# New order lists for the five engines of an adaLN block, from the turns of VectorE and GpSimd

**Profiler page.** One profiled execution on the slowest core, in us unless ns is written; L12 is line 12 of the kernel. 1 busy time (PEld: TensorE's weight loads), 2 busy tenths in 40 slices (PEclk: granted clock), 3 DMA queues, 4 the chain that ended last, 5 costly groups with the idle time before them and its releaser, 6 DMA issues. The chain is left out here.

```text
span 285.5 us, 4777 instructions; the slowest of 8 cores (278.3 to 285.5 us)
## 1 busy us (share of the span) xinstructions
PE 245.9 (86%) x1482; PEld 215.6 (76%) x1482; DVE 240.5 (84%) x498; ACT 139.5 (49%) x242; POOL 210.3 (74%) x237
## 2 busy tenths in 40 slices
...
DMA packets 3488, 10.36 MB, mean 36 GB/s; under 512 B 644, under 2 KB 900, under 8 KB 3208
## 3 DMA queue, kind: packets, MB, share of 16 engines
...
## 5 line engine op out<-in xcount | busy, mean ns | idle before, releaser
L1292 PE MATMUL bank<-wgu_hi,tailT_hi 128*128 128x352 f32 x128 | 43.0, 336 | 5.4 <-issue 3.4
L1292 PE MATMUL bank<-wgu_lo,tailT_hi 128*128 128x352 f32 x128 | 41.6, 325 | 0.0
L1292 PE MATMUL bank<-wgu_hi,tailT_lo 128*128 128x352 f32 x128 | 41.5, 324 | 0.0
L1292 PEld LDWEIGHTS bank<-wgu_hi,tailT_hi 128*128 128x128 f32 x128 | 24.3, 190 | 8.1 <-issue 4.8
L668 POOL TENSOR_TENSOR hq_v<-hh,hq_r 128x704 f32<-128x704 f32 (+1 forms) x17 | 23.7, 1391 | 8.2 <-DVE hq_r L1245 8.2
L677 POOL TENSOR_TENSOR hq<-hq_t,hq_ds 128x704 f32<-128x704 f32 (+1 forms) x17 | 22.7, 1335 | 8.6 <-DVE hq_t L1259 8.6
L537 POOL TENSOR_TENSOR rstd<-ve,half_neg 128x2 f32<-128x2 f32 (+1 forms) x20 | 17.9, 895 | 12.8 <-DVE ve L922 12.3
L879 ACT ACTIVATE sg<-bank 128x352 f32<-128x352 f32 x32 | 14.8, 464 | 22.7 <-PE bank L1292 22.5
L870 ACT ACTIVATE tailT_hi<-bank 128x512 fp32r<-128x512 f32 (+1 forms) x18 | 9.9, 549 | 31.9 <-PE bank L1532 25.0
L1292 PEld LDWEIGHTS bank<-wgu_lo,tailT_hi 128*128 128x128 f32 x128 | 24.2, 189 | 0.0
L1292 PEld LDWEIGHTS bank<-wgu_hi,tailT_lo 128*128 128x128 f32 x128 | 24.2, 189 | 0.0
...
## 6 DMA issues: line engine op xcount, KB each, us to landing
...
```

The source lines that it names most:

```text
L1292: last = pe.matmul(out_, a, w, start=n == 0, stop=n == len(pairs) - 1)
```

**Old kernel.**

- time, median of 3 runs: 286.16 us (285.98 to 286.32)
- profiled execution, slowest core: span 285.5 us
- spans of the 8 cores: 278.3 to 285.5 us
- TensorE (PE) busy: 245.9 us, 86%
- VectorE (DVE) busy: 240.5 us, 84%
- GpSimd (POOL) busy: 210.3 us, 74%
- ScalarE (ACT) busy: 139.5 us, 49%
- chain that ended last: 5% issue, 4% DVE, 3% PE, 2% POOL

**Reference program.**

```python
mod = (_silu(c) @ wmod).reshape(32, 6, 1, 256)          # sa, ca, ga, sb, cb, gb
h = _layernorm(x) * (1 + ca) + sa                       # x: (32, 512, 256)
x = x + ga * attn(h)
h = _layernorm(x) * (1 + cb) + sb
x = x + gb * ffn(h)

def attn(x):                                            # 16 heads of 16
    q, k, v = (split(( x @ W + b) @ W2 + b2) for each)
    q, k = elu(q) + 1, elu(k) + 1
    S = einsum('bhld,bhle->bhde', k, q)
    out = einsum('bhmd,bhde->bhme', v, S) / ((q * k).sum(-1) + 1e-6)[..., None]
    y = x + out @ Wo + bo
    return gamma * (y - mean) * rsqrt(var + 1e-3) + beta

def fp4(x):                                             # blocks of 16 of the last dim
    scale = max(max(abs(x)) / 6, 1e-12)
    return nearest(x / scale, [0, .5, 1, 1.5, 2, 3, 4, 6], with sign) * scale

def ffn(x):                                             # 256 -> 704 -> 256
    return fp4(silu(fp4(x) @ fp4(Wg).T) * (fp4(x) @ fp4(Wu).T)) @ fp4(Wd).T
```

**Change tried.** The strings of `ORDER` are replaced: the same steps in another order for each of the five engines. No step, no wait and no instruction is changed. In the weights' part `w_fill:0:0` on GpSimd and `w_step:0:0 w_grid:0:0` on VectorE come earlier, while `w_grid:0:1`, `w_grid:0:3` and the steps that turn the weights (`w_turn`) come later against the attention of batches 0 and 1. In the middle, single steps change places with their neighbours; in the last stage the sequence for each tile stays nearly what it was. A cut of the diff:

```diff
--- before.py
+++ after.py
@@ -35,131 +35,124 @@
 ORDER = {
     "sync": """
-        shift:0:3 shift:1:3 residual:0:1 shift:2:3 residual:0:3 residual:1:1 residual:1:3 residual:2:1
-        residual:2:3 residual:3:1 residual:3:2 residual:3:3""",
+        shift:0:3 shift:1:3 shift:2:3 residual:0:3 residual:0:1 residual:1:3 residual:1:1 residual:2:1 residual:2:3
+        residual:3:2 residual:3:1 residual:3:3""",
     "gpsimd": """
-        w_fit:0:0 stats:0:0 w_fit:0:1 w_fit:0:2 set_rows set_wo project_qk:0:0 project_qk:0:1 w_fit:0:3
-        project_qk:0:2 project_qk:0:3 w_fill:0:0 w_fill:0:1 shift:0:0 shift:0:1 shift:0:2 shift:0:3 w_fill:0:2
-        w_fill:0:3 stats:1:0 y_stats:0:0 y_norm:0:0 y_stats:0:1 x1_stats:0:0 y_norm:0:1 project_qk:1:0
-        project_qk:1:1 modulate:0:0 project_qk:1:2 project_qk:1:3 modulate:0:1 x_fit:0:0 shift:1:0 shift:1:1
-        shift:1:2 x_fill:0:0 shift:1:3 x_fit:0:1 x1_stats:0:1 x_fill:0:1 modulate:0:2 modulate:0:3 stats:2:0
...
-        modulate:3:3 h_fill:2:3.- x_fit:3:3 residual:2:0 h_fit:3:0.- x_fill:3:3 residual:2:1 h_fill:3:0.-
-        residual:2:2 h_fit:3:1.- residual:2:3 h_fill:3:1.- h_fit:3:2.- h_fill:3:2.- h_fit:3:3.0 h_fit:3:3.1
-        residual:3:0 residual:3:1 h_fill:3:3.0 h_fill:3:3.1 residual:3:2 residual:3:3""",
+        w_fit:0:0 w_fill:0:0 stats:0:0 w_fit:0:1 set_wo set_rows w_fit:0:2 project_qk:0:0 project_qk:0:1 w_fit:0:3
+        project_qk:0:2 project_qk:0:3 shift:0:0 shift:0:1 shift:0:2 shift:0:3 w_fill:0:1 w_fill:0:2 stats:1:0 w_fill:0:3
+        y_stats:0:0 y_stats:0:1 y_norm:0:0 y_norm:0:1 project_qk:1:0 project_qk:1:1 x1_stats:0:0 project_qk:1:2
+        modulate:0:0 project_qk:1:3 modulate:0:1 x_fit:0:0 shift:1:0 shift:1:1 shift:1:2 shift:1:3 x_fill:0:0 x_fit:0:1
+        x1_stats:0:1 x_fill:0:1 modulate:0:2 stats:2:0 modulate:0:3 x_fit:0:2 h_fit:0:0.- y_stats:1:0 y_norm:1:0
...
+        h_fill:2:3.- residual:2:0 h_fit:3:0.- x_fit:3:3 h_fill:3:0.- x_fill:3:3 h_fit:3:1.- residual:2:1 h_fill:3:1.-
+        residual:2:2 h_fit:3:2.- residual:2:3 h_fill:3:2.- residual:3:0 h_fit:3:3.0 h_fit:3:3.1 h_fill:3:3.0
+        h_fill:3:3.1 residual:3:1 residual:3:2 residual:3:3""",
     "scalar": """
...
     "vector": """
-        set_c w_max:0:0 w_scale:0:0 set_sa w_invert:0:0 stats:0:0 w_step:0:0 set_qk stats_means:0:0
-        stats_join:0:0 w_max:0:1 w_grid:0:0 w_scale:0:1 w_invert:0:1 set_qk_row w_max:0:2 split_qk_row turn_h:0:0
-        w_scale:0:2 w_max:0:3 split_qk_row_low w_scale:0:3 w_invert:0:2 set_gates w_invert:0:3 w_step:0:1
-        project_qk:0:0 project_qk:0:1 set_rows project_qk:0:2 w_grid:0:1 project_qk:0:3 sum_heads:0:1 set_v
-        split_rows sum_heads:0:3 set_bv guard_qk:0:0 states:0:0 invert_qk:0:0 w_step:0:2 w_step:0:3
-        fold_v_low:0:0 fold_v:0:0 w_grid:0:2 w_grid:0:3 attend:0:0 attend:0:1 attend_low:0:0 attend_low:0:1
-        stats:1:0 stats_means:1:0 stats_join:1:0 w_turn:0:0 y_stats:0:0 y_means:0:0 y_join:0:0 w_turn:0:1
...
-        states:3:0 h_step:1:2.- gate_up:1:3.1 h_grid:1:2.- h_max:1:3.- h_scale:1:3.- fold_v_low:3:0
-        h_invert:1:3.- x_step:2:1 x_grid:2:1 turn_hidden:1:2 fold_v:3:0 residual:1:0 h_step:1:3.- h_grid:1:3.-
-        turn_tail:1.2:2.0 attend:3:0 attend:3:1 x_max:2:3 attend_low:3:0 gate_up:2:0.0 x_scale:2:3 attend_low:3:1
-        residual:1:1 turn_hidden:1:3 gate_up:2:0.1 x_invert:2:3 h_max:2:0.- h_scale:2:0.- h_invert:2:0.-
...
+        set_c w_max:0:0 w_scale:0:0 w_invert:0:0 set_sa w_step:0:0 w_grid:0:0 stats:0:0 stats_means:0:0 set_qk
+        stats_join:0:0 w_max:0:1 w_scale:0:1 w_invert:0:1 set_qk_row split_qk_row split_qk_row_low w_step:0:1 turn_h:0:0
+        w_max:0:2 w_scale:0:2 set_gates set_rows w_invert:0:2 project_qk:0:0 w_max:0:3 project_qk:0:1 w_scale:0:3
+        w_invert:0:3 split_rows set_v sum_heads:0:1 project_qk:0:2 project_qk:0:3 w_step:0:2 set_bv states:0:0
+        sum_heads:0:3 fold_v:0:0 guard_qk:0:0 invert_qk:0:0 fold_v_low:0:0 w_step:0:3 w_grid:0:1 w_grid:0:2 stats:1:0
+        attend:0:0 stats_means:1:0 attend:0:1 attend_low:0:0 attend_low:0:1 stats_join:1:0 w_turn:0:0 w_grid:0:3
+        y_stats:0:0 y_means:0:0 y_stats:0:1 y_join:0:0 y_means:0:1 y_join:0:1 turn_h:1:0 w_turn:0:1 x1_stats:0:0
+        x1_means:0:0 project_qk:1:0 x1_join:0:0 project_qk:1:1 x1_stats:0:1 project_qk:1:2 sum_heads:1:1 w_turn:0:2
...
+        gate_up:1:2.0 turn_hidden:1:1 x1_join:2:1 sum_heads:3:3 gate_up:1:2.1 guard_qk:3:0 h_max:1:2.- states:3:0
+        h_scale:1:2.- h_invert:1:2.- turn_tail:1.1:1.3 x_max:2:1 x_scale:2:1 fold_v_low:3:0 x_invert:2:1 fold_v:3:0
+        invert_qk:3:0 gate_up:1:3.0 h_step:1:2.- h_grid:1:2.- gate_up:1:3.1 h_max:1:3.- x_step:2:1 residual:1:0
+        h_scale:1:3.- x_grid:2:1 turn_hidden:1:2 h_invert:1:3.- attend:3:0 x_max:2:3 attend:3:1 attend_low:3:0
+        turn_tail:1.2:2.0 x_scale:2:3 h_step:1:3.- x_invert:2:3 h_grid:1:3.- gate_up:2:0.0 attend_low:3:1 residual:1:1
+        gate_up:2:0.1 h_max:2:0.- h_scale:2:0.- h_invert:2:0.- x_step:2:3 turn_hidden:1:3 x_grid:2:3 y_stats:3:0
...
+        h_step:3:1.- gate_up:3:2.0 h_grid:3:1.- residual:2:3 gate_up:3:2.1 h_max:3:2.- h_scale:3:2.- h_invert:3:2.-
+        turn_tail:3.1:3.3 turn_hidden:3:1 residual:3:0 h_step:3:2.- h_grid:3:2.- gate_up:3:3.0 h_max:3:3.0 h_scale:3:3.0
+        gate_up:3:3.1 h_max:3:3.1 h_invert:3:3.0 h_scale:3:3.1 h_invert:3:3.1 turn_tail:3.2:- turn_hidden:3:2
+        residual:3:1 h_step:3:3.0 h_step:3:3.1 h_grid:3:3.0 h_grid:3:3.1 residual:3:2 turn_tail:3.3:- turn_hidden:3:3
+        residual:3:3""",
     "tensor": """
-        set_c set_qk set_qk_row turn_h:0:0 set_rows project_qk:0:0 project_qk:0:1 project_qk:0:2 project_qk:0:3
-        set_v states:0:0 set_bv spread_g:0:0 fold_v:0:0 turn_r:0:0 attend:0:0 attend:0:1 w_turn:0:0 w_turn:0:1
-        spread_ln:0:0 project_o:0:0 project_o:0:1 project_o:0:2 project_o:0:3 turn_h:1:0 w_turn:0:2 w_turn:0:3
-        project_qk:1:0 project_qk:1:1 project_qk:1:2 project_qk:1:3 w_turn:0:4 spread_g:1:0 states:1:0 w_turn:0:5
...
+        set_c set_qk set_qk_row turn_h:0:0 set_rows project_qk:0:0 project_qk:0:1 set_v project_qk:0:2 project_qk:0:3
+        set_bv states:0:0 spread_g:0:0 fold_v:0:0 w_turn:0:0 turn_r:0:0 attend:0:0 attend:0:1 spread_ln:0:0 w_turn:0:1
+        project_o:0:0 project_o:0:1 project_o:0:2 project_o:0:3 turn_h:1:0 w_turn:0:2 project_qk:1:0 project_qk:1:1
+        project_qk:1:2 project_qk:1:3 w_turn:0:3 spread_g:1:0 states:1:0 w_turn:0:4 fold_v:1:0 turn_r:1:0 attend:1:0
+        turn_tail:-:0.0 attend:1:1 gate_up:0:0.0 spread_ln:1:0 w_turn:0:5 turn_tail:-:0.1 gate_up:0:0.1 project_o:1:0
...
 }
 
 
```

More of the change, by code:

```diff
@@ L43 @@
-        w_fill:0:3 stats:1:0 y_stats:0:0 y_norm:0:0 y_stats:0:1 x1_stats:0:0 y_norm:0:1 project_qk:1:0
-        project_qk:1:1 modulate:0:0 project_qk:1:2 project_qk:1:3 modulate:0:1 x_fit:0:0 shift:1:0 shift:1:1
-        shift:1:2 x_fill:0:0 shift:1:3 x_fit:0:1 x1_stats:0:1 x_fill:0:1 modulate:0:2 modulate:0:3 stats:2:0
-        h_fit:0:0.- y_stats:1:0 x_fit:0:2 x_fit:0:3 y_stats:1:1 h_fill:0:0.- y_norm:1:0 h_fit:0:1.- x_fill:0:2
-        y_norm:1:1 project_qk:2:0 project_qk:2:1 x1_stats:1:0 h_fill:0:1.- x_fill:0:3 project_qk:2:2
@@ L58 @@
-        residual:2:2 h_fit:3:1.- residual:2:3 h_fill:3:1.- h_fit:3:2.- h_fill:3:2.- h_fit:3:3.0 h_fit:3:3.1
-        residual:3:0 residual:3:1 h_fill:3:3.0 h_fill:3:3.1 residual:3:2 residual:3:3""",
-    "scalar": """
[L61 to L87, removed]
@@ L88 @@
-    "vector": """
-        set_c w_max:0:0 w_scale:0:0 set_sa w_invert:0:0 stats:0:0 w_step:0:0 set_qk stats_means:0:0
-        stats_join:0:0 w_max:0:1 w_grid:0:0 w_scale:0:1 w_invert:0:1 set_qk_row w_max:0:2 split_qk_row turn_h:0:0
-        w_scale:0:2 w_max:0:3 split_qk_row_low w_scale:0:3 w_invert:0:2 set_gates w_invert:0:3 w_step:0:1
-        project_qk:0:0 project_qk:0:1 set_rows project_qk:0:2 w_grid:0:1 project_qk:0:3 sum_heads:0:1 set_v
-        split_rows sum_heads:0:3 set_bv guard_qk:0:0 states:0:0 invert_qk:0:0 w_step:0:2 w_step:0:3
-        fold_v_low:0:0 fold_v:0:0 w_grid:0:2 w_grid:0:3 attend:0:0 attend:0:1 attend_low:0:0 attend_low:0:1
-        stats:1:0 stats_means:1:0 stats_join:1:0 w_turn:0:0 y_stats:0:0 y_means:0:0 y_join:0:0 w_turn:0:1
[L96 to L103, removed]
-        turn_h:2:0 gate_up:0:1.1 h_max:0:1.- x_step:0:2 h_scale:0:1.- h_invert:0:1.- x1_stats:1:0 x_grid:0:2
-        x_step:0:3 x1_means:1:0 turn_hidden:0:0 project_qk:2:0 x_grid:0:3 project_qk:2:1 x1_join:1:0
-        turn_tail:0.0:0.2 project_qk:2:2 h_step:0:1.- project_qk:2:3 h_grid:0:1.- gate_up:0:2.0 sum_heads:2:1
-        x1_stats:1:1 gate_up:0:2.1 h_max:0:2.- turn_hidden:0:1 sum_heads:2:3 x1_means:1:1 guard_qk:2:0
-        h_scale:0:2.- invert_qk:2:0 turn_tail:0.1:0.3 h_invert:0:2.- states:2:0 x_max:1:1 residual:0:0
-        x_scale:1:1 x_invert:1:1 gate_up:0:3.0 h_step:0:2.- h_grid:0:2.- gate_up:0:3.1 h_max:0:3.- h_scale:0:3.-
-        h_invert:0:3.- x_step:1:1 fold_v_low:2:0 x_grid:1:1 turn_hidden:0:2 h_step:0:3.- residual:0:1 fold_v:2:0
```

(67 more changed lines are left out.)

66 lines of the change are left out of this document (47 added, 19 removed).

**After the run.** Faster: a run takes 5.1% less time than it did.

The new order takes 271.5 us (median of 4, 270.94 to 271.71) against 286.2 us before: ratio 0.9491, 95% interval 0.9473 to 0.9509.

A forecast was written before the change was run, and what follows sets the result against it. VectorE was taken to bound the kernel between the loads and the last stage. From 286.2 us, 2 us of stretching and 1.5 us of idle time came off, about 282.7; predicted 282.8 us, range 278 to 288.

The forecast's parts named there:

- VectorE's busy time held waiting for GpSimd: Over 20 to 260 us: the two engines stretch each other's steps; a rounding step takes 854 ns shortest, 1049 median, 1750 longest.
- the first 20 us are the loads': Start of the kernel: DMA at 0.87 and VectorE busy 7.53 us, so the loads rule and this end stays.
- the last stage stays nearly as long: Last stage: one tile's chain, with the same steps in nearly the same order, so this end stays.
- the 5.42 us said to remain for the store: End of the kernel: after the last residual 5.42 us remain for the store.
- that term: VectorE's rounding steps: the median step pays 0.2 us, about 7 us over 34 steps, of which some 2 us is won.
- The other fused steps: VectorE's fused steps besides the 34 rounding steps: they pay likewise for overlap with GpSimd; no size given.
- The reason given for the quarter: Over 20 to 260 us: 218.86 us of VectorE and 193.47 of GpSimd work in 240 must overlap, whatever the order.
- 1.5 us of VectorE's idle time: Of about 21 us idle over 20 to 260 us, order wins 1 to 2, above all in the stretch from 60 us.
- The rival that did not come: First feed-forward: TensorE waits for later-turned weights, granted clock falls, one more such stretch costs some 3 us: 289 us; slower 0.28.

**Why the forecast had the direction right and the size wrong.**

**The main cause.** The new order is faster because VectorE's instructions with two SBUF operands and GpSimd's instructions meet less often. When they meet, the later one mostly waits for the earlier to finish. In the old order 59 of VectorE's 103 such steps were stretched, by 33.0 us in all, in the new order 29, by 11.4 us; GpSimd's own stretching went from 27.5 to 16.3 us. With each listed GpSimd step replaced by memsets, which read nothing, none was stretched and the old order took 252.1 us instead of 286.0; with those memsets made longer than the original steps it still took 258.0 to 258.7 us. In the new order the same replacement gave 263.6 us: without the collisions the new order has no lead left.

**The waiting is one for the other, not a slowdown in parallel.** A VectorE step of the old order, with the GpSimd instruction that was in flight and the one after it (timeline):

```profile
179.17 1.06 POOL L651 TENSOR_TENSOR xq_v<-h,xq_r 128x512 f32<-128x512 f32 x1 [1.22 <-DVE xq_r L1185]
...
179.23 1.75 DVE L1252 SCALAR_TENSOR_TENSOR hq_t<-hq_a,hq_v 128x704 f32<-128x704 f32 x1
...
180.19 1.38 POOL L687 TENSOR_TENSOR y_out<-f_o,x1l 128x256 f32<-128x256 f32 x1
```

GpSimd's `xq_v` ends at 180.23 and VectorE's step, begun at 179.23, ends at 180.98, 0.75 us later; alone it takes 0.88. This is the same wherever it was looked for: of VectorE's 704-column rounding steps in both orders, all 8 cores, 173 were stretched by a GpSimd step in flight, and each of them ended 0.74 to 0.76 us after that step. The next GpSimd step in turn takes 1.38 us instead of 0.72, as it waits for VectorE's. So a collision can cost on both engines. The Trainium skill, page "SBUF — State Buffer", section "Who interferes with whom", says that a VectorE instruction with two SBUF inputs contends with a GpSimd instruction that reads SBUF but not with one that only writes it, that this contention is for an exclusive lock, and that the order of issue decides who blocks. The traces agree: 59 of 103 stretched with reads, none with memsets; one kind of GpSimd step that reads SBUF is an exception here, as told at the end.

**What was right.** That VectorE's busy time held waiting for GpSimd, that the new order would take some of it out, that the first 20 us are the loads' (the attention's first input was ready at 27.6 and 27.7 us), and that the last stage stays nearly as long (the last product `hh` came 12.3 us earlier, the last output 13.3). In that stage a reading was wrong, without harm to the sum: the 5.42 us said to remain for the store after the last residual hold the wait for the last tile, whose residual ended at 283.2 us; behind it 2.2 us remain.

**What was wrong: the size of that term.** The forecast took the median excess of one kind of step, 0.2 us, times the 34 rounding steps of the hidden tile, 7 us, and let the new order win a quarter of it, 2 us. The other fused steps were to pay likewise, but nothing was put down for them. The 7 us came out, and by luck: those 34 steps were over by 7.4 us in the old order, but the second of the two roundings has its median at its short time (0.89 us), and a few long waits make up for it. (The terms add up to 282.7 where the forecast says 282.8; that changes nothing.) What failed is the rest. VectorE's 103 two-operand steps were over by 33.0 us, of which 21.6 went: 4.7 of 7.4 us on the 34 steps, and 16.9 of 25.6 us on the other 69 (the small scale steps, the rounding of the feed-forward's input, the split `oT_lo`, the weights' steps). GpSimd's own stretching, 27.5 us, was not in the sum either. So the share was wrong too, two thirds and not a quarter: the excess is not a small cost on each step but a turn waited for, 0.1 to 2.6 us on those that collide, and it is gone where they don't.

The reason given for the quarter, that two engines with 219 and 193 us of work in 240 must overlap, looked at the wrong sum. Only 64 us of VectorE's work, at its short times, has two SBUF operands; with GpSimd's 186 us that makes 250 us, which by this estimate fits in turns into 269. The rest of VectorE's work reads PSUM or one operand and ran beside GpSimd at a small cost: 14 of those 395 steps were stretched, by 6.9 us, in the old order and 7, by 4.3 us, in the new.

**What was wrong: idle time.** 1.5 us of VectorE's idle time were to be won. It rose, from 45.0 to 49.6 us on the slowest core and from 38.6 to 46.8 us in the mean of the eight. With GpSimd's reads taken out of both orders the new one was 11.5 us slower (263.6 against 252.1 us): it gave up a good order of dependences for one in which the two engines collide less. Taking the reads out is worth 33.9 us in the old order (286.0 - 252.1) and 7.9 in the new (271.5 - 263.6). The difference, 26.0 us, less the 11.5 leaves the gain to within 0.2 us; that is the same four times put another way and proves nothing by itself. The memsets are a few per cent shorter than the steps they stand for, so the 33.9 and the 7.9 us hold some time of shorter steps as well; with longer memsets the old order still gained 27.3 us. The gap of 11.5 us has the same edit on both sides.

**What was overlooked: the stage between the loads and the first feed-forward.** The weights' rounding has some of VectorE's longest two-operand steps (one took 3.77 us in the old order, 1.2 us in the new). With the new order up to that stage's end and the old one behind it the kernel took 280.3 us, with the old order first and the new one from there on 278.9 us: about 40% and 50% of the gain.

**The rival that did not come.** A later rounding and turning of the weights was to starve TensorE and lower the clock. The granted clock from 60 to 80 us rose, from 0.91 to 0.98, in the last 26 us from 0.80 to 1.00, and on the slowest core as a whole from 0.946 to 0.968. The weights' steps came later in the list but not in time: the first split of the turned weights was done at 54.0 us instead of 64.7. That this kept the clock up is likely and was not tested.
